# Graph layer with residual and layer norm: two of the four block sums of a seven-product piece made by a transfer that accumulates

### What is the reference?

```python
# x: 4096 x 256, adj: 4096 x 4096, weight: 256 x 256, t: 1 value, all float32
ts = t[0]
support = x @ weight
g = (1.0 - ts) * support + ts * (adj @ support)
out = _layernorm(x + g, axis=-1)     # (v - mean) / sqrt(var + 1e-5)
```

### Which lines change?

The blocks of a piece are stored as A11, A22, A12, A21. Before, VectorE made SA = A21 - A11, SB = A21 - A22, SC = SA - A22 and A12 + SC. After, the signs are all plus: SA = A21 + A11 and SB = A21 + A22 are made by two transfers on GpSimd's queue, a copy of A21 into both places and then a transfer that adds A11 and A22 onto them; VectorE still makes SC = SA + A22 and A12 + SC. SyncE loads only three of the four blocks of such a piece. The two sums now have two buffers, taken in turn; for the first two seven-product pieces GpSimd waits for nothing. The signs of the `x` sums and of the drain follow. ScalarE's and VectorE's work on the three sums is cut into two instructions each (SA and SB together, SC alone).

```diff
-        adj_sum = sb("adj_sum", [P, 3, COLS])
+        adj_sum = sb("adj_sum", [P, 2, 2, COLS])
+        adj_mix = sb("adj_mix", [P, COLS])
...
-                sp.dma_start(adj_raw[:, n % RAW, :, :], adjt[q, k, :, :, :]).then_inc(adj_landed[n % RAW], 16)
+                kept = slice(0, 3 if k in SEVEN[q] else BLOCKS)
+                sp.dma_start(adj_raw[:, n % RAW, kept, :], adjt[q, k, :, kept, :]).then_inc(adj_landed[n % RAW], 16)
...
+        @block.gpsimd
+        def _(pool):
+
+            for i, (q, k) in enumerate(SEVENS):
+                if i >= 2:
+                    pool.wait_ge(lo_made, LO[SEVENS[i - 2]])
+                if q > 0 and k == SEVEN[q][0]:
+                    pool.wait_ge(v_made, q)
+                pool.dma_start(adj_sum[:, i % 2, :, :], adjt[q, k, :, A21:A21 + 1, :].broadcast_to((P, 2, COLS))) \
+                    .then_inc(a21_landed, 16)
+                pool.wait_ge(a21_landed, (i + 1) * 16)
+                pool.dma_start(adj_sum[:, i % 2, :, :], adjt[q, k, :, A11:A22 + 1, :],
+                               accum_op=ALU.add).then_inc(added, 16)
...
-                nc.scalar.activation(adj_hi[:, s, A11:A22 + 1, :], adj_raw[:, n % RAW, A11:A22 + 1, :],
+                nc.scalar.activation(adj_hi[:, s, 0:3, :], adj_raw[:, n % RAW, 0:3, :], ACT.Copy).then_inc(hi_made, 1)
+                act.wait_ge(sums_made, SUMS[q, k])
+                nc.scalar.activation(adj_hi[:, s, A21, :], adj_raw[:, n % RAW, A21, :], ACT.Copy).then_inc(hi_made, 1)
+                act.wait_ge(used, SLOT[q, k] + 1 - SLOTS + 1)
+                act.wait_ge(added, SUMS[q, k] * 16)
+                nc.scalar.activation(adj_hi[:, (s + 1) % SLOTS, 0:2, :], adj_sum[:, (SUMS[q, k] - 1) % 2, :, :],
                                      ACT.Copy).then_inc(hi_made, 1)
...
                 dve.wait_ge(adj_landed[n % RAW], landing(n) * 16)
+                dve.wait_ge(added, SUMS[q, k] * 16)
                 if SUMS[q, k] > 1:
                     dve.wait_ge(lo_made, LO[SEVENS[SUMS[q, k] - 2]])
-                done = (SUMS[q, k] - 1) * 2
-                nc.vector.tensor_tensor(mixed[:, SA:SB + 1, :], raw[:, A21:A21 + 1, :].broadcast_to((P, 2, COLS)),
-                                        raw[:, A11:A22 + 1, :], ALU.subtract).then_inc(sum_steps, 1)
-                dve.wait_ge(sum_steps, done + 1)
-                nc.vector.tensor_tensor(mixed[:, SC, :], mixed[:, SA, :], raw[:, A22, :],
-                                        ALU.subtract).then_inc(sum_steps, 1)
-                dve.wait_ge(sum_steps, done + 2)
-                nc.vector.tensor_tensor(raw[:, A21, :], raw[:, A12, :], mixed[:, SC, :],
-                                        ALU.add).then_inc(sums_made, 1)
+                nc.vector.tensor_tensor(adj_mix[:, :], mixed[:, SA, :], raw[:, A22, :], ALU.add).then_inc(sum_steps, 1)
+                dve.wait_ge(sum_steps, SUMS[q, k])
+                nc.vector.tensor_tensor(raw[:, A21, :], raw[:, A12, :], adj_mix[:, :], ALU.add).then_inc(sums_made, 1)
```

More of the change, by code:

```diff
@@ L23 @@
 PIECES = TILES // PIECE
-A11, A22, A21, A12 = range(BLOCKS)
+A11, A22, A12, A21 = range(BLOCKS)
 SIDE = {A11: 0, A12: 0, A21: 1, A22: 1}
@@ L66, in order @@
             if k in SEVEN[q]:
-                n_slot, n_hi, n_lo, n_sums = n_slot + 2, n_hi + 3, n_lo + 2, n_sums + 1
+                n_slot, n_hi, n_lo, n_sums = n_slot + 2, n_hi + 4, n_lo + 3, n_sums + 1
                 sums[q, k] = n_sums
@@ L111, in gnn_resnorm @@
         z = sb("z", [P, BLOCKS, COLS])
-        shared = sb("shared", [P, 2, COLS])
-        f_raw = shared[:, 0, :].rearrange("p (a b) -> p a b", a=4)
+        f_raw = sb("f_raw", [P, 4, P])
+        shared = adj_sum[:, 0, :, :]
         w_raw = sb("w_raw", [P, HALVES * C])
@@ L118, in gnn_resnorm @@
         t_col = sb("t_col", [P, 1])
+        minus_t = sb("minus_t", [P, 1])
         one_minus_t = sb("one_minus_t", [P, 1])
@@ L154, in gnn_resnorm @@
         t_made = sem("t_made")
+        minus_t_made = sem("minus_t_made")
+        a21_landed = sem("a21_landed")
+        added = sem("added")
         sum_steps = sem("sum_steps")
@@ L272, in high @@
                     return
-                nc.scalar.activation(adj_hi[:, s, A11:A22 + 1, :], adj_raw[:, n % RAW, A11:A22 + 1, :],
-                                     ACT.Copy).then_inc(hi_made, 1)
[L275 to L280, removed]
+                nc.scalar.activation(adj_hi[:, s, 0:3, :], adj_raw[:, n % RAW, 0:3, :], ACT.Copy).then_inc(hi_made, 1)
[4 more added lines that the diff above has]
+                nc.scalar.activation(adj_hi[:, (s + 1) % SLOTS, 0:2, :], adj_sum[:, (SUMS[q, k] - 1) % 2, :, :],
+                                     ACT.Copy).then_inc(hi_made, 1)
+                nc.scalar.activation(adj_hi[:, (s + 1) % SLOTS, 2, :], adj_mix[:, :], ACT.Copy).then_inc(hi_made, 1)
             def x_high(k):
@@ L291, in f_high @@
                 act.wait_ge(f_made, f + 1)
-                nc.scalar.activation(f_hi[:, f, :, :], f_raw, ACT.Copy).then_inc(f_hi_made, 1)
+                nc.scalar.activation(f_hi[:, f, :, :], f_raw[:, :, :], ACT.Copy).then_inc(f_hi_made, 1)
             def z_high(q):
@@ L387, in form_sums @@
                 n = q * PIECES + k
-                raw, mixed = adj_raw[:, n % RAW, :, :], adj_sum
+                raw, mixed = adj_raw[:, n % RAW, :, :], adj_sum[:, (SUMS[q, k] - 1) % 2, :, :]
                 dve.wait_ge(adj_landed[n % RAW], landing(n) * 16)
+                dve.wait_ge(added, SUMS[q, k] * 16)
                 if SUMS[q, k] > 1:
                     dve.wait_ge(lo_made, LO[SEVENS[SUMS[q, k] - 2]])
-                done = (SUMS[q, k] - 1) * 2
-                nc.vector.tensor_tensor(mixed[:, SA:SB + 1, :], raw[:, A21:A21 + 1, :].broadcast_to((P, 2, COLS)),
-                                        raw[:, A11:A22 + 1, :], ALU.subtract).then_inc(sum_steps, 1)
-                dve.wait_ge(sum_steps, done + 1)
-                nc.vector.tensor_tensor(mixed[:, SC, :], mixed[:, SA, :], raw[:, A22, :],
-                                        ALU.subtract).then_inc(sum_steps, 1)
-                dve.wait_ge(sum_steps, done + 2)
-                nc.vector.tensor_tensor(raw[:, A21, :], raw[:, A12, :], mixed[:, SC, :],
-                                        ALU.add).then_inc(sums_made, 1)
+                nc.vector.tensor_tensor(adj_mix[:, :], mixed[:, SA, :], raw[:, A22, :], ALU.add).then_inc(sum_steps, 1)
+                dve.wait_ge(sum_steps, SUMS[q, k])
+                nc.vector.tensor_tensor(raw[:, A21, :], raw[:, A12, :], adj_mix[:, :], ALU.add).then_inc(sums_made, 1)
             def low(q, k):
@@ L416, in low @@
                 seven = k in SEVEN[q]
-                dve.wait_ge(hi_made, HI[q, k] - (1 if seven else 0))
+                dve.wait_ge(hi_made, HI[q, k] - (2 if seven else 0))
                 nc.vector.tensor_tensor(adj_lo[:, s, :, :], adj_raw[:, n % RAW, :, :], adj_hi[:, s, :, :].bitcast(F32),
@@ L421, in low @@
                     s = (s + 1) % SLOTS
+                    dve.wait_ge(hi_made, HI[q, k] - 1)
+                    nc.vector.tensor_tensor(adj_lo[:, s, 0:2, :], adj_sum[:, (SUMS[q, k] - 1) % 2, :, :],
+                                            adj_hi[:, s, 0:2, :].bitcast(F32), ALU.subtract).then_inc(lo_made, 1)
                     dve.wait_ge(hi_made, HI[q, k])
-                    nc.vector.tensor_tensor(adj_lo[:, s, 0:3, :], adj_sum[:, :, :],
-                                            adj_hi[:, s, 0:3, :].bitcast(F32), ALU.subtract).then_inc(lo_made, 1)
+                    nc.vector.tensor_tensor(adj_lo[:, s, 2, :], adj_mix[:, :], adj_hi[:, s, 2, :].bitcast(F32),
+                                            ALU.subtract).then_inc(lo_made, 1)
             def x_forms(k):
@@ L432, in x_forms @@
                     dve.wait_ge(f_lo_made, f)
-                nc.vector.tensor_tensor(f_raw[:, F7, :], b12, b22, ALU.add).then_inc(f_steps, 1)
-                nc.vector.tensor_tensor(f_raw[:, F5, :], b12, b11, ALU.subtract).then_inc(f_steps, 1)
+                nc.vector.tensor_tensor(f_raw[:, F7, :], b22, b12, ALU.subtract).then_inc(f_steps, 1)
+                nc.vector.tensor_tensor(f_raw[:, F5, :], b11, b12, ALU.subtract).then_inc(f_steps, 1)
                 dve.wait_ge(f_steps, 3 * f + 2)
-                nc.vector.tensor_tensor(f_raw[:, F6, :], b11, f_raw[:, F7, :], ALU.subtract).then_inc(f_steps, 1)
+                nc.vector.tensor_tensor(f_raw[:, F6, :], b11, f_raw[:, F7, :], ALU.add).then_inc(f_steps, 1)
                 dve.wait_ge(f_steps, 3 * f + 3)
-                nc.vector.tensor_tensor(f_raw[:, F4, :], b21, f_raw[:, F6, :], ALU.add).then_inc(f_made, 1)
+                nc.vector.tensor_tensor(f_raw[:, F4, :], b21, f_raw[:, F6, :], ALU.subtract).then_inc(f_made, 1)
             def x_low(k):
@@ L450, in f_low @@
                 dve.wait_ge(f_hi_made, f + 1)
-                nc.vector.tensor_tensor(f_lo[:, f, :, :], f_raw, f_hi[:, f, :, :].bitcast(F32),
```

(10 more changed lines are left out.)

### What did one profiled run look like?

How to read it: one execution, slowest core, us unless ns; L and a number is a source line. 1 busy time by engine, 2 the same in 40 slices (tenths; PEclk the granted TensorE clock), 3 DMA queues, 4 the chain that set the end, 5 groups by cost and what they waited for, 6 DMA issues and landing times.

```text
span 378.0 us, 4230 instructions
## 1 busy us (share of the span) xinstructions
PE 367.4 (97%) x1707; PEld 305.6 (81%) x1707; DVE 303.1 (80%) x337; ACT 196.1 (52%) x180; POOL 0.2 (0%) x4
## 2 busy tenths in 40 slices
PE   8999999999999999999999999999999999999991
PEld 4878888888898888888889888888889888887990
DVE  4779799989967996968974999695995799679274
ACT  4676667744433579546423459656252356934012
POOL 0000000000000000000000000000000000000000
PEclk9999999999999999999999999999999999999996
DMA  7999775578573466785843546869466435792002
GB/s 218 398 413 374 319 260 170 212 261 310 215 272 138 141 222 201 251 342 206 323 159 132 194 196 222 251 238 397 153 216 246 140 142 218 218 344 107 2 0 111
DMA packets 18867, 84.42 MB, mean 223 GB/s; under 512 B 2208, under 2 KB 2720, under 8 KB 10656
## 3 DMA queue, kind: packets, MB, share of 16 engines
q1 hardware_dynamic: 17696, 79.70, 58.5%
q10 hardware_dynamic: 1152, 4.46, 2.9%
HBM read 79.95 MB, written 4.19 MB: 223 GB/s over the span
## 4 chain that ended last, share of the span: by engine, by line
PE 89%; DVE 4%; DMA 3%; SPq 2%; ACT 1%; issue 1%; ACTq 0%; DVEq 0%
PE banks L640 83%; PE banks L710 5%; DMA adj_raw<-adj_cols 3%; PE banks L745 2%; SPq L222 2%; DVE adj_lo L418 1%; DVE z L460 1%; ACT adj_hi L271 1%; SPq L208 0%; ACT rows_x L319 0%; DVE rows_x L621 0%; DVE stats L513 0%; DVE shared L469 0%; DVE shared L464 0%; DVE shared L474 0%
## 5 line engine op out<-in xcount | busy, mean ns | idle before, releaser
L418 DVE TENSOR_TENSOR adj_lo<-adj_raw,adj_hi 128x2048 fp32r<-128x2048 f32 x61 | 138.9, 2288 | 35.7 <-ACT adj_hi L276 19.5
L640 PE MATMUL banks<-adj_hi,x_hi 128*128 128x512 f32 (+1 forms) x415 | 159.7, 385 | 1.4 <-DVE adj_lo L418 1.4
L640 PE MATMUL banks<-adj_lo,x_hi 128*128 128x512 f32 (+1 forms) x415 | 158.9, 383 | 0.0
L640 PE MATMUL banks<-adj_hi,x_lo 128*128 128x512 f32 (+1 forms) x415 | 158.9, 383 | 0.0
L271 ACT ACTIVATE adj_hi<-adj_raw 128x2048 fp32r<-128x2048 f32 x44 | 84.0, 1915 | 58.4 <-PE banks L640 42.6
L640 PEld LDWEIGHTS banks<-adj_hi,x_hi 128*128 128x128 f32 x415 | 78.0, 188 | 17.6 <-issue 1.2
L640 PEld LDWEIGHTS banks<-adj_hi,x_lo 128*128 128x128 f32 x415 | 78.0, 188 | 15.3
L640 PEld LDWEIGHTS banks<-adj_lo,x_hi 128*128 128x128 f32 x415 | 78.0, 188 | 15.1
L273 ACT ACTIVATE adj_hi<-adj_raw 128x1024 fp32r<-128x1024 f32 x17 | 18.0, 1060 | 38.4 <-PE banks L640 36.0
L423 DVE TENSOR_TENSOR adj_lo<-adj_sum,adj_hi 128x1536 fp32r<-128x1536 f32 x17 | 29.8, 1752 | 8.7 <-ACT adj_hi L279 8.7
L279 ACT ACTIVATE adj_hi<-adj_sum 128x1536 fp32r<-128x1536 f32 x17 | 25.3, 1486 | 16.6 <-PE banks L710 11.1
(11 more groups left out here) (67 smaller groups left out, 270.6 us busy)
## 6 DMA issues: line engine op xcount, KB each, us to landing
adj_raw<-adj_cols SPq DMA_DIRECT2D x61, 1024.0 KB, 4.9
rows_x<-x_rows SPq DMA_DIRECT2D x31, 256.0 KB, 6.9
z<-x_cols SPq DMA_DIRECT2D x16, 256.0 KB, 5.1
adj_raw<-adj_cols SPq DMA_DIRECT2D x12, 256.0 KB, 6.8
out<-rows_x ACTq DMA_DIRECT2D x3, 1024.0 KB, 8.4
out<-rows_x ACTq DMA_DIRECT2D x1, 512.0 KB, 2.6
out<-rows_x ACTq DMA_DIRECT2D x2, 256.0 KB, 2.0
rows_x<-x_rows ACTq DMA_DIRECT2D x2, 128.0 KB, 4.5
```

Of the source, the lines that this page charges most:

```text
L418: nc.vector.tensor_tensor(adj_lo[:, s, :, :], adj_raw[:, n % RAW, :, :], adj_hi[:, s, :, :].bitcast(F32), ALU.subtract).then_inc(lo_made, 1)
L640: mm = nc.tensor.matmul(ps, wp, ap[:, s, b, cols], start=(first and i == 0), stop=(last and i == 2))
```

### What were the times without the change?

| what | before |
|---|---|
| time, median of 3 runs | 380.09 us (379.99 to 380.42) |
| time of the profiled execution | 379.77 us |
| its span | 378.0 us |
| PE busy | 367.4 us (97%) |
| DVE busy | 303.1 us (80%) |
| ACT busy | 196.1 us (52%) |
| POOL busy | 0.2 us |
| DMA moved | 84.42 MB, mean 223 GB/s |
| share of the chain that ended last | PE 89%, DVE 4%, DMA 3% |

### What happened to the run time?

Run time went up by 3.1%.

The kernel with the change takes 391.58 us (median of 4, 391.07 to 393.25) against 380.04 us for the kernel before in the same runs: a ratio of 1.031, 95% interval 1.029 to 1.033. It is 11.5 us slower. The profiled spans are 389.8 and 378.0 us.

The account below looks back on a forecast made before the run. TensorE was taken to set the time, with loads setting what comes before its long run of matmuls. 380.1 us plus 5.2 for the early 2 MB, less some 0.5, gave 384.8 us, range 381.3 to 389.5 (8 in 10).

Parts of the forecast that it names:

- The direction: Whole kernel: slower by over 0.2%, chance 0.82; within 0.2% had 0.12, faster by over 0.2% had 0.06.
- the first cause: At the start, GpSimd's unguarded 2 MB runs beside the first loads on full DMA engines, delaying the fourth piece 5.2 us.
- I expect them in time: Later pairs, 1 MB in two steps, have about 10 us to land; a 1 MB load lands in 4.9 us.
- a part behind the fourth piece: At the start, some 0.5 us of the 5.2 us was taken off for transfers going on after that piece.
- if the adding transfers cost the engines no more than plain ones: Condition on the 384.8 us sum; if adding in place costs twice, the two adding transfers at the start bring 2.6 us more.
- a late pair as a way to be slower still: In each stage, VectorE waits if pairs of transfers take over 10 us to land; no size given.
- the saved VectorE time is worth nothing: The 1.22 us sum leaves VectorE 17 times, 20.8 us in all, counted as nothing because those sums delay no matmul.

### Why was the prediction wrong?

The prediction was 384.8 us, 381.3 to 389.5, clearly slower: a delay of 4.7 us at the start and nothing else. Measured were 391.6 us. The direction and the first cause were right. The step that failed most is "I expect them in time", said of the later pairs of transfers: they came late and cost 4.9 us, which the sum had put at nothing. Two smaller misses are the clock after the delay (1.4 us, left out) and the size of the delay (1.1 us too low). In the traces the last stage's run of matmuls ends 12.1 us later (351.8 against 339.7 us), which comes apart as below.

**The main cause.** GpSimd's first four transfers wait for no other engine, only for one another, so their 2 MB run beside the loads that TensorE is waiting for. With these transfers early and every later pair cut down to one transfer the kernel took 388.50 us; with the first transfer held until the fifth piece was split, and nothing else different, 379.25 us. These 9.25 us are the cost of the start there; in the trace of the kernel with the change it is 5.8 us of delay and 1.4 us of clock. The Trainium skill (DMA: Bandwidth & Descriptors, section SWDGE vs HWDGE vs iDMA) says that transfers issued from GpSimd and from the other engines go into different queues inside each DMA engine, and that the engine goes round among them. The trace agrees in that both were served side by side: in the first 30 us GpSimd's queue held 27.3% of the engines' time and SyncE's 64.6%, though TensorE needed only the latter.

**The delay of the start was undersized.** The prediction put the 2 MB at the rate of 401 GB/s, 5.2 us, took 0.5 off for a part behind the fourth piece, and had 4.7. The long run of matmuls began 5.8 us later (29.40 against 23.59), and 7.0 us later (30.09 against 23.09) between the two kernels of 388.50 and 379.25 us. The clause that failed is "if the adding transfers cost the engines no more than plain ones". The engines' time per transfer can be worked out from the shares of GpSimd's queue. 17 copies and 17 adding transfers took 20.6% of 389.8 us, 80.3 us; 2 copies and 17 adding ones took 13.2% of 377.3 us, 49.8 us. The difference is 15 copies at 2.0 us, and leaves 2.7 us for an adding one. With the second transfer plain, all 34 took 15.3% of 389.0 us, 59.5 us, so a plain one takes 1.5 us. By these averages the four transfers at the start cost 9.4 us of all 16 engines, and in the first 30 us of the trace GpSimd's queue had 27.3%, 8.2 us, not 5.2. But by 25 us, when the fourth piece had landed, only three of them (1.57 MB) had passed. They had 22.7% of the engines' time, 5.7 us, about the delay, where the rate of 401 GB/s gives 3.9. So it is partly luck that the 4.7 us came near: too low a price and too many bytes ahead of the fourth piece partly cancel. The adding itself has a small part in it: with a plain second transfer the queue had 19.9% of those 25 us, 5.0 us, and the run began 5.1 us late instead of 5.8.

**The clock was left out of the sum.** TensorE was idle almost half of the time from 20 to 30 us, and in the next ten the granted clock was 0.88, a mean between its two levels, 2.4 and 1.2 GHz. The 375 matmuls of the long run took 86.64 instead of 85.26 us: 1.4 us. In the other two kernels with the early transfers they took 86.88 us (clock 0.90) and 88.05 us (0.70). A delay at the head of this row of matmuls cost more than itself each time.

**"I expect them in time" was wrong for the later pairs.** The prediction gave a pair about 10 us to land, and took heart from 4.9 us for a 1 MB load. In the third stage VectorE was ready for the sums about 12.3 us after it had freed the buffer that GpSimd was waiting for (239.56 to 251.9 us). But the pair is two transfers in series, each with its own way to landing, on engines that are now busier: 6.20 + 0.29 + 10.36 = 16.9 us. VectorE waited 4.87 us, the pieces split ahead were used up, and TensorE stood idle 1.9 us; the clock of 0.83 took another 1.6 us (39.32 us for 165 matmuls, 37.70 elsewhere). In all the later pairs account for 4.9 us. The Trainium skill (DMA: Bandwidth & Descriptors, section Anatomy of one DMA — SWDGE (gpsimd) path) has a fit of 2.0 us plus the bytes over 436 GB/s for one such transfer, an estimate of 3.2 us for 512 KB; no transfer of GpSimd's landed so fast beside SyncE's loads, as the shortest of the pair's second ones took 5.5 us and the median 8.5. The prediction named a late pair as a way to be slower still, at over 10 us; it gave no price.

**Series and adding.** Two plain transfers in series are late too: with a plain second transfer and nothing else changed the kernel took 390.1 us, and the stages between lost 4.6 us instead of 4.9. With one adding transfer in place of each later pair, and the first held back, VectorE waited for none of the later sums, and the time was 379.25 us. That edit also halves the bytes; but the one transfer landed hardly sooner (8.0 us in the median, against 8.5), so the landing that is gone is the likely reason. No run shows it by itself. Once the start is cleared, adding counts: with the first transfer held back and the pairs as in the change, two executions gave 385.5 and 389.1 us (two more were longer still), and with a plain second transfer 381.3 us.

**That the saved VectorE time is worth nothing was right.** In the kernel that took 379.25 us VectorE has all of its saving. The stretch from the first matmul of the long run to the end of that run in the last stage took 316.2 us, as in the kernel before (316.1).

So 4.7 forecast, 1.1 more of delay, 1.4 of clock at the start and 4.9 of late pairs make 12.1 us; the last stretch gives 0.3 back, which leaves the 11.8 us between the two spans. Measured each alone, the start cost 9.25 us, and the later pairs 4.6 us (2.6 to 6.6; with the first two pieces given one plain, held transfer each, the kernel took 381.9, 384.8 and 386.2 us, and 388.7 once, against 379.7). Together that is 13.8 and not 11.5, though the interval nearly covers the gap. Both have a share of clock that comes and goes, which may be the rest; it was not shown.

### What carries over to other kernels?

Here the transfers that waited for nothing ran when the kernel could least spare the DMA engines: give such a transfer a start condition even where its buffer is free from the beginning. Price a chain of transfers by the time to landing under load, one after the other, against the time from its release to its use, not by bytes. Work taken from an engine that delays nobody is worth nothing, and whatever replaces it must be priced in full.

### What did the runs show of the hardware?

- A transfer of 512 KB that adds in place took 2.7 us of all 16 DMA engines, a plain one 1.5 us, and a copy of one block into two places 2.0 us, all on GpSimd's queue beside SyncE's loads (worked out from queue shares as above).
- Idle times of TensorE of 1.8 to 1.9 us near 250 us were followed by a clock of about 0.83 over ten us in three kernels, and by 1.00 in a fourth (1.87 us). Such a stall cost itself or almost twice that.
- With pairs that land late, executions of one kernel lay further apart: 385.5 and 389.1 us with the first transfer held back, 381.9 to 386.2 us with the later pairs alone (and longer ones of both), where the kernel before stayed within 1.7 us (379.4 to 381.1).
